# First layer of a position-dependent convolution on two column halves of the matrix array, and edge taps of a 3x3 convolution on seven rows

## The chip, the cores and the metric

The kernel runs on one core of one Trainium2 chip. The metric is the time of one execution on the device in microseconds (us). Five engines work side by side, each through its own queue in order: TensorE (PE in the profile, its weight loads PEld), VectorE (DVE), ScalarE (ACT), GpSimd (POOL) and SyncE (SP, which issues the transfers). Semaphores order them among each other.

## What is computed

Input `x` is 16 images of 256 channels, 56 x 56 pixels, fp32. Two layers, each `x = x + layer(group_norm(x))`:

```python
# layer 0, xn = _gn(x): a 3x3 filter for every pixel and group of 16 channels
t = relu(bn(einsum('bchw,oc->bohw', xn, w1)))          # 256 -> 64 channels: the "first layer"
weight = einsum('bchw,oc->bohw', t, w2) + b2           # 64 -> 9 taps x 16 groups
x = x + (weight * patches(xn)).sum(axis=taps)          # 9 shifted copies of xn
# layer 1: a 3x3 convolution, 256 -> 256 channels, weights scale * sign(w), padding 1
x = x + conv3x3(_gn(x), scale * sign(w))
```

## The kernel before

Channels lie on 128 partitions, two to a partition (`KT = 2`, index `t`). An image is cut into seven blocks of eight rows (`NB = 7`, `ROWS = 8`); a row is stored 57 wide (`WP`), so that a block is 456 columns (`WIDE`) and a tap of the 3x3 window is a shifted slice (`tap_of`). Images run one after the other, images 2 to 15 in a hardware loop of two images a turn. A step (image `n`, block `j`, in the order `j` = 0 to 6) does on each engine, in an order written out by hand in `step`, part of several things at once:

- The first layer for the next block (`hidden`, L922): the normalised image `XN` in fp32 times `W1`, two matmuls (one for each `t`) of 456 columns into the PSUM bank HID. The 64 hidden channels stand twice in `W1`, so partitions 0 to 63 and 64 to 127 of the result are the same. In the trace an fp32 matmul is two records, two passes.
- ScalarE (`hidden`, L494) makes the fp16 activations `T` from all 128 partitions (L499), and in place in PSUM the same activations times 2048 of partitions 64 to 127 (L503). VectorE (`low_activations`, L719) subtracts one from the other (L723) and leaves in the upper half of `T` what fp16 lost. So `T` holds high parts below, low parts above.
- TensorE makes from `T` the three weight tiles of a block (`weight_tile`, L939), ScalarE (L510) and VectorE (L729) split them into high and low parts `WZ`, and TensorE spreads them over the channels (`broadcast`, L954, three matmuls of 32 rows each into banks BCAST to BCAST + 2), row of taps by row of taps.
- VectorE multiplies with the shifted `XN` (L695, L697, L699, L702, L710), GpSimd adds the products (L425), VectorE adds the last one and the mean (L716).
- Layer 1 for an earlier block (`convolve`, L962; `conv_block`): block `j - 2` of image `n - 1` in step `j` of image `n`, and for `j` = 0 and 1 blocks 5 and 6 of image `n - 2`. So block 0 is convolved in a step 2 and block 6 in a step 1. It is 72 fp16 matmuls of 456 columns (two output halves `o` x two `t` x nine taps `k` x high and low part `h`), cut into pieces of 6, 12, 8, 18, 14 and 14 between the other work. Its input `HL` is made by ScalarE (L521, L527) and VectorE (L737), its residual is added by VectorE (L744).

The order on TensorE in a step: broadcast of tap row 0, `hidden` of the next block, 6 convolution matmuls, weight tile 2 of this block, 12, broadcast of row 1, 8, weight tile 0 of the next block, 18, broadcast of row 2, 14, weight tile 1 of the next block, 14. The first broadcast of a step waits until L716 of the step before is done; the second and third wait for the products of the row before. The first nine blocks have no convolution yet; there TensorE adds half of the products (L997). The last image's layer 1 is computed at the end in another way (L1075). ScalarE also sums values and squares for both group normalisations (L454), for the next image in steps 0 to 3. VectorE turns the sums into a scale and bias for layer 1's normalisation in step 1 and for the next image in step 4.

Of the kernel before, what the change touches and what calls it, by code (L numbers as in the profile page):

```python
# [26 lines left out]
ALU = mybir.AluOpType  # L27
ACT = mybir.ActivationFunctionType

P = 128  # L30
KT = 2
# [3 lines left out]
NB = H // ROWS  # L35
PIX = H * W
HP = H + 2
WP = W + 1
WIDE = ROWS * WP
FLAT = HP * WP + 4  # L40
TAPS = 9
MID = 64
# [6 lines left out]
LOSCALE = 2048.0  # L49
# [9 lines left out]
def later(value):  # L59

    return not isinstance(value, int) or value > 0
# [10 lines left out]
def program(nc, x, w1t, bn, w2t, b2_rows, conv_w, tap_sel, group_avg, identity, half_scale, low_mask, out):  # L72
# [23 lines left out]
    with ExitStack() as ctx:  # L96
        def sb(name, shape, dt=F32):
            return ctx.enter_context(nc.sbuf_tensor(name, shape, dt))

        def sem(name):  # L100
            return ctx.enter_context(nc.semaphore(name))
# [4 lines left out]
        XN = sb("XN", [P, KT, FLAT])  # L106
        HL = sb("HL", [P, 2, KT, FLAT], F16)
        PROD = sb("PROD", [P, TAPS - 1, KT, WIDE])
        T = sb("T", [P, 2, WIDE], F16)
        WH = sb("WH", [TPT * WROWS, 2, WIDE], F16)  # L110
        WZ = sb("WZ", [TPT * WROWS, 2, WT, WIDE], F16)
        CW = sb("CW", [P, KT, TAPS, KT * P], F16)
        W1 = sb("W1", [P, KT, 2 * MID])
        W2 = sb("W2", [P, 2, TAPS * WROWS], F16)
        B2 = sb("B2", [TPT * WROWS, 3, WT])
        SEL = sb("SEL", [TPT * WROWS, TPT, P], F16)
# [4 lines left out]
        BNF = sb("BNF", [P, 9])  # L121
# [17 lines left out]
        PS = ctx.enter_context(nc.psum_tensor("PS", [P, 8, 512], F32))  # L139

        HID, WTILE, BCAST, UP, CONV = 0, 1, 2, 5, 6
# [23 lines left out]
        u_ready = sem("u_ready")  # L165
        t_ready = sem("t_ready")
# [63 lines left out]
        def inner(j):  # L230

            return slice(WP * (1 + ROWS * j) + 1, WP * (1 + ROWS * (j + 1)) + 1)

        def tap_of(j, k):
            di, dj = divmod(k, 3)
            start = WP * (ROWS * j + di) + dj
            return slice(start, start + WIDE)

        def pixels(ap):

            return ap.rearrange("p t (r c) -> p t r c", c=WP)[:, :, :, 0:W]
# [25 lines left out]
        def norm_block(im, j):  # L267

            if j < NB - 2:
# [15 lines left out]

        x_half = [X[:, b, :, :].rearrange("p t s -> p (t s)").bitcast(F16) for b in range(2)]
        per_chunk = [2 * NP * KT * (WP * n + 2) for _, n in CHUNKS]
        MIXED = [x_half[q % 2][:, begin:begin + per_chunk[q]].rearrange("p (h i t s) -> p h i t s", h=2, i=NP, t=KT)
                 for q, begin in enumerate((0, 0, 0, per_chunk[1]))]
# [28 lines left out]
        def _(sp):  # L318
# [8 lines left out]
            for i in range(2 * KT):  # L327
                t, half = divmod(i, 2)
                part = slice(half * PIX // 2, (half + 1) * PIX // 2)
                sp.dma_start(X[:, 0, t, part], x_dram[0, :, t, part]).then_inc(first_loaded[i], 16)  # L330
            for dst, src in ((GAVG[:, :], group_avg), (W1[:, :, :], w1t), (BN[:, :], bn), (W2F[:, :], w2t),
                             (B2[:, 0, :], b2_rows), (SEL[:, :, :], tap_sel), (HSC[:, :], half_scale), (MASK[:, :], low_mask),
# [113 lines left out]
        def _(act):  # L446
# [47 lines left out]
            def hidden(g, buf):  # L494

                act.wait_ge(hidden_done, g + 1)
                if later(g - 1):
                    act.wait_ge(tile_done, (g - 1) * WT)
                act.activation(T[:, buf, :], PS[:, HID, 0:WIDE], ACT.Relu, bias=BNF[:, 5:6], scale=BNF[:, 8:9]  # L499
                               ).then_inc(u_ready, 1)  # L500
                low = PS[MID:P, HID, 0:WIDE]
                act.wait_ge(u_ready, 2 * g + 1)
                act.activation(low, low, ACT.Relu, bias=BNF[MID:P, 7:8], scale=BNF[MID:P, 6:7]).then_inc(u_ready, 1)  # L503

            def high(g, i, buf):

# [46 lines left out]
            normalise(0, 0, 1)  # L553
            act.wait_ge(consts_ready, BN_SETUP)
            hidden(0, 0)
            act.wait_ge(consts_ready, SETUP)
            act.wait_ge(border_ready, 2)
# [3 lines left out]
            def step(im):  # L561
                for j in range(NB):
                    nxt = next_block(im, j)
                    if nxt:
                        n, parity, b = nxt
                        g, buf = n * NB + b, (parity + b) % 2
                        hidden(g, buf)
# [60 lines left out]
        def _(dve):  # L628
# [51 lines left out]
            def shifted(j, k, count=1, step=1):  # L680

                one = XN[:, :, tap_of(j, k)]
                return bass.AP(one.tensor, one.offset, [list(one.ap[0]), [step, count], list(one.ap[1]), list(one.ap[2])])
# [6 lines left out]
            def products(g, parity, j, row):  # L690

                dve.wait_ge(bcast_done, g * WT + row + 1)
                slots_free(g, row)
                if row == 0:
                    dve.tensor_tensor(PROD[:, 0:3, :, :], weights(0, 3), shifted(j, 0, 3), ALU.mult).then_inc(prod_done, 3)  # L695
                elif row == 1:
                    dve.tensor_tensor(PROD[:, 3:6:2, :, :], weights(3, 2, 2), shifted(j, 3, 2, 2), ALU.mult  # L697
                                      ).then_inc(prod_done, 2)
                    dve.scalar_tensor_tensor(out=PROD[:, 4, :, :], in0=weights(4)[:, 0, :, :], scalar=BACK[:, parity, 0:1],  # L699
                                             in1=XN[:, :, tap_of(j, 4)], op0=ALU.add, op1=ALU.mult).then_inc(prod_done, 1)  # L700
                else:
                    dve.tensor_tensor(PROD[:, 6:8, :, :], weights(6, 2), shifted(j, 6, 2), ALU.mult).then_inc(prod_done, 2)  # L702

            def last_product(g, j):

                if not early(g):
                    dve.wait_ge(prod_done, g * TAPS + SUMS)
                elif g > 0:
                    dve.wait_ge(added, g * SUMS)
                dve.tensor_tensor(LAST if early(g) else LAST_TAP, weights(8)[:, 0, :, :], XN[:, :, tap_of(j, 8)], ALU.mult  # L710
                                  ).then_inc(prod_done, 1)
# [6 lines left out]

            def low_activations(g, buf):  # L719

                dve.wait_ge(u_ready, 2 * g + 2)
                low = T[MID:P, buf, :]
                dve.scalar_tensor_tensor(out=low, in0=low, scalar=-LOSCALE, in1=PS[MID:P, HID, 0:WIDE],  # L723
                                         op0=ALU.mult, op1=ALU.add).then_inc(t_ready, 1)

            def low_rows(g, i, buf):

# [29 lines left out]
            for piece in range(PIECES):  # L757
                t, quarter = divmod(piece, PIECES // KT)
                if quarter % 2 == 0:
# [4 lines left out]
                                         op0=ALU.mult, op1=ALU.mult, accum_out=PART[:, 0, 1, piece:piece + 1]  # L764
# [21 lines left out]
            setup(dve.tensor_scalar(B2[:, 1, :], B2[:, 0, :], WSCALE, None, ALU.mult), 14)  # L786
            setup(dve.tensor_scalar(B2[:, 2, :], B2[:, 1, :], MASK[:, :], None, ALU.mult))
            low_activations(0, 0)
            low_rows(0, 0, 0)
            low_rows(0, 1, 0)  # L790
# [8 lines left out]
            def step(im):  # L799
                n, parity = im.n, im.parity  # L800
                for j in range(NB):
# [11 lines left out]
                    if nxt:  # L813
                        low_activations(next_g, buf)
# [106 lines left out]
        def _(pe):  # L921
            def hidden(n, b):  # L922

                g = n * NB + b
                pe.wait_ge(xn_ready, g + 1)
                if later(g):
                    pe.wait_ge(t_ready, g)
                for t in range(KT):
                    ins = pe.matmul(PS[:, HID, 0:WIDE], W1[:, t, :], XN[:, t, inner(b)], start=t == 0, stop=t == KT - 1)  # L929
                ins.then_inc(hidden_done, 1)  # L930

            def weight_tile(g, i, buf):
# [23 lines left out]

            tile_order = [(t, k, h) for t in range(KT) for k in range(TAPS) for h in range(2)]
            conv_order = [(o, t, k, h) for o in range(KT) for t, k, h in tile_order]  # L960

            def convolve(n, b, begin, end):  # L962

                for o, t, k, h in conv_order[begin:end]:
                    first, last = (t, k, h) == tile_order[0], (t, k, h) == tile_order[-1]
                    if first and o == 0 and isinstance(n, int) and (n, b) == (0, 0):
                        pe.wait_ge(last_ready, EARLY)
                    if first and o == 0:
                        pe.wait_ge(low_ready, (n * NB + min(b + 1, NB - 1) + 1) * KT)
                    if first and later((n * NB + b) * KT + o - 1):  # L970
                        pe.wait_ge(final_done, (n * NB + b) * KT + o - 1)
                    ins = pe.matmul(PS[:, CONV + o, 0:WIDE], CW[:, t, k, P * o:P * (o + 1)], HL[:, h, t, tap_of(b, k)],  # L972
                                    start=first, stop=last)
                    if last:
                        ins.then_inc(conv_done, 1)
# [26 lines left out]
            group_average(0, 0)  # L1002
            pe.wait_ge(chain[0], 3)
            hidden(0, 0)
            pe.wait_ge(consts_ready, SETUP)
            weight_tile(0, 0, 0)
            weight_tile(0, 1, 0)

            def step(im):
                n, parity = im.n, im.parity  # L1010
                for j in range(NB):
# [13 lines left out]
                    if c:  # L1025
                        convolve(c[0], c[2], 0, 6)
                    if im.here:
                        weight_tile(g, 2, buf)
                    if c:
                        convolve(c[0], c[2], 6, 18)  # L1030
# [107 lines left out]
```

## Time and profile before

| | |
|---|---|
| median of 3 runs | 2127.07 us (2125.91 to 2128.99) |
| profiled execution | 2127.5 us, of which its span is 2125.7 |
| granted TensorE clock, mean | 0.996 of 2.4 GHz |
| TensorE busy | 2057.0 us, 97% |
| VectorE busy | 1833.5 us, 86% |
| GpSimd busy | 1659.5 us, 78% |
| ScalarE busy | 1224.7 us, 58% |

The share of busy time is an average over stages. Matmuls overlap in the array, so the busy time of TensorE is longer than what it streams; how far apart two matmuls start tells more than how long one lasts. Idle time stands in the time line in brackets, with what ended it.

### The profile page before, as it was taken

What the parts mean: (1) busy time and instruction counts of PE and PEld (TensorE: products, weight loads), DVE (VectorE), ACT (ScalarE), POOL (GpSimd) and SP (SyncE); (2) the same over time, 40 slices, a digit from 0 to 9 for tenths busy, and PEclk for the clock granted to TensorE, in tenths of its full rate; (3) what the DMA queues carried; (4) which work ended last, traced back from release to release, by engine and by line L of the source; (5) the groups of instructions that cost most, each with busy time, mean ns of one, the idle gap of its engine ahead of it and who ended that gap; (6) DMA issues with size and microseconds to landing.
All of it is one profiled execution on the core that took longest, in us unless ns stands there. A gap on an engine that the chain in (4) does not pass through costs nothing.

```text
span 2125.7 us, 31869 instructions
## 1 busy us (share of the span) xinstructions
PE 2057.0 (97%) x10284; PEld 979.8 (46%) x10284; DVE 1833.5 (86%) x2028; ACT 1224.7 (58%) x2001; POOL 1659.5 (78%) x789
## 2 busy tenths in 40 slices
PE   4779999999999999999999999999999999999999
PEld 2334444444444444444444444444444444444455
DVE  6988888888888888898888888888888888889866
ACT  6657465665656557565565646556565665644431
POOL 4767888788887888888788888888888788888861
PEclk9989999999999999999999999999999999999999
DMA  4100202002020200202002020200202001000011
GB/s 175 61 1 18 87 27 86 19 27 89 27 88 27 86 30 27 87 27 87 26 21 87 27 89 27 87 27 27 89 27 87 27 34 75 32 22 23 27 44 53
DMA packets 36154, 108.06 MB, mean 51 GB/s; under 512 B 2960, under 2 KB 30704, under 8 KB 31984
## 3 DMA queue, kind: packets, MB, share of 16 engines
q1 hardware_dynamic: 35952, 105.62, 12.9%
q8 instruction: 96, 1.57, 0.3%
q14 instruction: 106, 0.87, 0.1%
HBM read 54.23 MB, written 51.38 MB: 50 GB/s over the span
## 4 chain that ended last, share of the span: by engine, by line
PE 82%; DVE 8%; issue 5%; ACT 4%; DMA 0%; SPq 0%; DVEq 0%; ACTq 0%; POOL 0%; POOLq 0%
PE PS L972 61%; PE PS L929 7%; PE PS L939 5%; PE PS L954 4%; PE PS L1075 3%; ACT JUNK_X L454 2%; DVE WZ L729 1%; PE PS L997 1%; DVE HL L737 1%; DVE PROD L697 1%; DVE PROD L695 1%; ACT PS L521 1%; DVE PROD L702 1%; ACT WH L510 1%; DVE PROD L699 0%
## 5 line engine op out<-in xcount | busy, mean ns | idle before, releaser
L972 PE MATMUL PS<-HL,CW 128*128 128x456 f16 x7560 | 1562.1, 356 | 5.6 <-DVE HL L737 4.5
L425 POOL TENSOR_TENSOR X<-X,PROD 128x912 f32<-128x912 f32 x618 | 1311.5, 2122 | 119.8 <-DVE PROD L697 49.7
L972 PEld LDWEIGHTS PS<-HL,CW 128*128 128x128 f16 x7560 | 714.6, 97 | 757.0 <-issue 97.2
L510 ACT ACTIVATE WH<-PS,B,MASK 96x456 f16<-96x456 f32 x336 | 243.7, 725 | 334.6 <-PE PS L939 327.8
L454 ACT ACTIVATE JUNK_X<-X 128x784 f16<-128x784 f32 (+1 forms) x464 | 410.9, 888 | 10.5 <-POOL X L425 10.5
L425 POOL TENSOR_TENSOR X<-PROD 128x912 f32<-128x912 f32 x103 | 219.1, 2128 | 213.7 <-DVE PROD L695 213.7
L695 DVE TENSOR_TENSOR PROD<-PS,XN 128x2736 f32<-128x2736 f32 x112 | 336.5, 3004 | 49.2 <-PE PS L954 46.3
L702 DVE TENSOR_TENSOR PROD<-PS,XN 128x1824 f32<-128x1824 f32 x112 | 230.3, 2057 | 84.6 <-PE PS L954 62.4
L499 ACT ACTIVATE T<-PS,BNF 128x456 f16<-128x456 f32 x112 | 81.9, 731 | 360.6 <-PE PS L929 360.6
L697 DVE TENSOR_TENSOR PROD<-PS,XN 128x1824 f32<-128x1824 f32 x112 | 230.0, 2053 | 44.8 <-PE PS L954 30.4
L729 DVE SCALAR_TENSOR_TENSOR WZ<-PS,B,WH 96x456 f16<-96x456 f32 x336 | 228.5, 680 | 22.3 <-ACT WH L510 21.7
L929 PE MATMUL PS<-XN,W 128*128 128x456 f32 x448 | 204.4, 578 | 4.7 <-ACT XN L491 4.1
L939 PE MATMUL PS<-T,W 128*96 128x456 f16 x672 | 187.3, 360 | 16.4 <-DVE WZ L729 13.0
L521 ACT ACTIVATE PS<-X,NORM_UP 128x448 f32<-128x448 f32 x210 | 151.6, 722 | 78.5 <-DVE HL L737 52.2
L744 DVE SCALAR_TENSOR_TENSOR X<-PS,CSC,X 128x448 f32<-128x448 f32 x210 | 142.5, 679 | 10.9 <-PE PS L972 6.8
L737 DVE TENSOR_TENSOR HL<-PS,HL 128x448 f16<-128x448 f32 x210 | 129.9, 618 | 22.9 <-ACT PS L521 22.9
L954 PE MATMUL PS<-WZ,SEL 32*128 32x456 f16 x1008 | 124.2, 362 | 23.1 <-DVE PROD L695 17.5
L699 DVE SCALAR_TENSOR_TENSOR PROD<-PS,BACK,XN 128x912 f32<-128x912 f32 x112 | 129.6, 1157 | 0.0
L491 ACT ACTIVATE XN<-X,NORM_UP 128x896 f32<-128x896 f32 x112 | 125.6, 1122 | 1.7 <-DVE NORM_UP L666 1.7
L716 DVE SCALAR_TENSOR_TENSOR PROD<-PS,BACK,PROD 128x912 f32<-128x912 f32 x103 | 120.3, 1168 | 3.7
L527 ACT ACTIVATE HL<-X,NORM_UP 128x896 f16<-128x896 f32 x105 | 117.9, 1123 | 0.0
L939 PEld LDWEIGHTS PS<-T,W 128*96 128x96 f16 x672 | 78.5, 123 | 80.7 <-DVE T L723 13.7
(79 smaller groups left out, 1045.2 us busy)
## 6 DMA issues: line engine op xcount, KB each, us to landing
out_dram<-X SPq DMA_DIRECT2D x111, 448.0 KB, 2.9
X<-x_dram SPq DMA_DIRECT2D x30, 1568.0 KB, 9.7
X<-x_dram SPq DMA_DIRECT2D x4, 784.0 KB, 6.4
X<-conv_w_dram SPq DMA_DIRECT2D x1, 2304.0 KB, 11.8
out_dram<-X SPq DMA_DIRECT2D x2, 224.0 KB, 1.9
X<-w2t_dram SPq DMA_DIRECT2D x1, 144.0 KB, 7.3
W<-w1t_dram SPq DMA_DIRECT2D x1, 128.0 KB, 7.8
SEL<-sel_dram SPq DMA_DIRECT2D x1, 72.0 KB, 6.7
```

What stands on the lines that cost most here:

```text
L425: pool.tensor_tensor(acc, PROD[:, 0, :, :] if i == 1 else acc, PROD[:, k, :, :], ALU.add).then_inc(added, 2 if i == 1 else 1)
L454: act.activation(junk, src, func, accum_out=PART[:, kind, h, piece:piece + 1]).then_inc(sums_ready[kind], 1)
L510: act.activation(WH[:, buf, :], PS[0:TPT * WROWS, WTILE, 0:WIDE], ACT.Identity, bias=B2[:, 2, i:i + 1], scale=MASK[:, :]).then_inc(high_re ...
L521: act.activation(pixels_of_one(PS[:, UP, 0:WIDE]), pixels_of_one(X1[:, parity, t, wide_of(b)]), ACT.Identity, bias=bias, scale=scale).then ...
L695: dve.tensor_tensor(PROD[:, 0:3, :, :], weights(0, 3), shifted(j, 0, 3), ALU.mult).then_inc(prod_done, 3)
L697: dve.tensor_tensor(PROD[:, 3:6:2, :, :], weights(3, 2, 2), shifted(j, 3, 2, 2), ALU.mult).then_inc(prod_done, 2)
L702: dve.tensor_tensor(PROD[:, 6:8, :, :], weights(6, 2), shifted(j, 6, 2), ALU.mult).then_inc(prod_done, 2)
L729: dve.scalar_tensor_tensor(out=WZ[:, buf, i, :], in0=PS[0:TPT * WROWS, WTILE, 0:WIDE], scalar=B2[:, 1, i:i + 1], in1=WH[:, (buf + i) % 2, ...
L929: ins = pe.matmul(PS[:, HID, 0:WIDE], W1[:, t, :], XN[:, t, inner(b)], start=t == 0, stop=t == KT - 1)
L939: ins = pe.matmul(PS[0:TPT * WROWS, WTILE, 0:WIDE], W2[:, h, TPT * WROWS * i:TPT * WROWS * (i + 1)], T[:, buf, :], start=h == 0, stop=h == 1)
L954: ins = pe.matmul(PS[:, BCAST + r, 0:WIDE], SEL[rows, r, :], WZ[rows, buf, row, :], start=True, stop=True)
L972: ins = pe.matmul(PS[:, CONV + o, 0:WIDE], CW[:, t, k, P * o:P * (o + 1)], HL[:, h, t, tap_of(b, k)], start=first, stop=last)
```

## The change

The first layer runs as four matmuls in place of two: for each `t`, the first 228 columns of the block (four of its eight rows) go to the 64 array columns whose results land on partitions 0 to 63, and the last 228 to the 64 columns for partitions 64 to 127. `W1` holds the 64 hidden channels once. ScalarE then makes the high parts in two instructions, each from one half of the partitions into partitions 0 to 63 of `T`, and the scaled activations in one instruction over all 128 partitions and 228 columns. VectorE makes the low parts in two instructions, which read the high parts on partitions 0 to 63 and write partitions 64 to 127. The counts of the semaphore `u_ready` follow (three a block in place of two).

In the convolution the taps of block 0 that look one row up and the taps of block 6 that look one row down leave out the row that lies outside of the image (399 columns in place of 456), and the taps run in the order 3, 0, 1, 2, 6, 7, 8, 4, 5, so that the first and the last are of full width.

```diff
-        W1 = sb("W1", [P, KT, 2 * MID])
+        W1 = sb("W1", [P, KT, MID])
...
+        CONV_TAPS = (3, 0, 1, 2, 6, 7, 8, 4, 5)
+
+        def inside(b, k):
+
+            di = k // 3
+            return slice(WP if (b, di) == (0, 0) else 0, WIDE - WP if (b, di) == (NB - 1, 2) else WIDE)
+
+        PART_WIDE = WIDE // 2
+
+        def units(half):
+            return slice(MID * half, MID * (half + 1))
+
+        def columns(half):
+            return slice(PART_WIDE * half, PART_WIDE * (half + 1))
...
-                act.activation(T[:, buf, :], PS[:, HID, 0:WIDE], ACT.Relu, bias=BNF[:, 5:6], scale=BNF[:, 8:9]
-                               ).then_inc(u_ready, 1)
-                low = PS[MID:P, HID, 0:WIDE]
-                act.wait_ge(u_ready, 2 * g + 1)
-                act.activation(low, low, ACT.Relu, bias=BNF[MID:P, 7:8], scale=BNF[MID:P, 6:7]).then_inc(u_ready, 1)
+                for half in range(2):
+                    part = units(half)
+                    act.activation(T[0:MID, buf, columns(half)], PS[part, HID, 0:PART_WIDE], ACT.Relu,
+                                   bias=BNF[part, 5:6], scale=BNF[part, 8:9]).then_inc(u_ready, 1)
+                both = PS[:, HID, 0:PART_WIDE]
+                act.wait_ge(u_ready, 3 * g + 2)
+                act.activation(both, both, ACT.Relu, bias=BNF[:, 7:8], scale=BNF[:, 6:7]).then_inc(u_ready, 1)
...
-                dve.wait_ge(u_ready, 2 * g + 2)
-                low = T[MID:P, buf, :]
-                dve.scalar_tensor_tensor(out=low, in0=low, scalar=-LOSCALE, in1=PS[MID:P, HID, 0:WIDE],
-                                         op0=ALU.mult, op1=ALU.add).then_inc(t_ready, 1)
+                dve.wait_ge(u_ready, 3 * g + 3)
+                for half in range(2):
+                    ins = dve.scalar_tensor_tensor(out=T[MID:P, buf, columns(half)], in0=T[0:MID, buf, columns(half)], scalar=-LOSCALE,
+                                                   in1=PS[units(half), HID, 0:PART_WIDE], op0=ALU.mult, op1=ALU.add)
+                ins.then_inc(t_ready, 1)
...
-                    ins = pe.matmul(PS[:, HID, 0:WIDE], W1[:, t, :], XN[:, t, inner(b)], start=t == 0, stop=t == KT - 1)
+                    for half in range(2):
+                        ins = pe.matmul(PS[units(half), HID, 0:PART_WIDE], W1[:, t, :], XN[:, t, inner(b)][:, columns(half)],
+                                        start=t == 0, stop=t == KT - 1)
...
-            tile_order = [(t, k, h) for t in range(KT) for k in range(TAPS) for h in range(2)]
+            tile_order = [(t, k, h) for t in range(KT) for k in CONV_TAPS for h in range(2)]
...
-                    ins = pe.matmul(PS[:, CONV + o, 0:WIDE], CW[:, t, k, P * o:P * (o + 1)], HL[:, h, t, tap_of(b, k)],
+                    rows = inside(b, k)
+                    ins = pe.matmul(PS[:, CONV + o, rows], CW[:, t, k, P * o:P * (o + 1)], HL[:, h, t, tap_of(b, k)][:, rows],
                                     start=first, stop=last)
```

## Rows read from the trace of the kernel before

**Rows 1.** The page: busy time of each engine; shares of the chain that ended last.
```profile
PE 2057.0 (97%) x10284; PEld 979.8 (46%) x10284; DVE 1833.5 (86%) x2028; ACT 1224.7 (58%) x2001; POOL 1659.5 (78%) x789
...
PE 82%; DVE 8%; issue 5%; ACT 4%; DMA 0%; SPq 0%; DVEq 0%; ACTq 0%; POOL 0%; POOLq 0%
```

**Rows 2.** Groups by line and shape: busy us, mean ns of one, idle before.
```profile
L499 ACT ACTIVATE T<-PS,BNF 128x456 f16<-128x456 f32 x112 | 81.9, 731 | 360.6 <-PE PS L929 360.6
L503 ACT ACTIVATE PS<-PS,BNF 64x456 f32<-64x456 f32 x112 | 77.9, 695 | 3.7
...
L723 DVE SCALAR_TENSOR_TENSOR T<-T,PS 64x456 f16<-64x456 f16 x112 | 70.9, 633 | 8.0 <-ACT PS L503 4.4
...
L895 DVE SCALAR_TENSOR_TENSOR X<-PS,CSW,X 128x448 f32<-128x448 f32 x30 | 19.0, 677 | 13.3 <-PE PS L1075 13.3
...
L895 DVE SCALAR_TENSOR_TENSOR X<-PS,CSW,X 128x224 f32<-128x224 f32 x10 | 4.1, 448 | 3.4 <-PE PS L1075 3.4
```

**Rows 3.** Time line of TensorE, image 8, step 5: start us, duration us, instruction.
```profile
1108.49 0.37 PE L954 MATMUL PS<-WZ,SEL 32*128 32x456 f16 x3
1108.79 1.80 PE L929 MATMUL PS<-XN,W 128*128 128x456 f32 x4
1110.42 1.32 PE L972 MATMUL PS<-HL,CW 128*128 128x456 f16 x6
...
1116.62 3.64 PE L972 MATMUL PS<-HL,CW 128*128 128x456 f16 x18
1120.18 0.37 PE L954 MATMUL PS<-WZ,SEL 32*128 32x456 f16 x3
...
1126.38 0.37 PE L954 MATMUL PS<-WZ,SEL 32*128 32x456 f16 x3
```

**Rows 4.** Time line of TensorE's weight loads, first layer in the next step.
```profile
1126.68 0.30 PEld L929 LDWEIGHTS PS<-XN,W 128*128 128x128 f32 x2 [0.20 <-issue]
1127.17 0.19 PEld L929 LDWEIGHTS PS<-XN,W 128*128 128x128 f32 x1 [0.19 <-issue]
1127.55 0.19 PEld L929 LDWEIGHTS PS<-XN,W 128*128 128x128 f32 x1 [0.20 <-issue]
```

**Rows 5.** Time line of TensorE in the tail: matmuls of 456, then of 228 columns.
```profile
2108.57 4.79 PE L1075 MATMUL PS<-X,CW 128*128 128x456 f16 x24
2113.19 2.52 PE L1075 MATMUL PS<-X 128*128 128x228 f16 x24
2115.55 2.52 PE L1075 MATMUL PS<-X,CW 128*128 128x228 f16 x24
```

**Rows 6.** Time line of TensorE, image 8, steps 1 and 2.
```profile
1035.44 0.37 PE L954 MATMUL PS<-WZ,SEL 32*128 32x456 f16 x3
...
1053.91 0.37 PE L954 MATMUL PS<-WZ,SEL 32*128 32x456 f16 x3 [0.23 <-DVE PROD L716]
...
1056.36 1.33 PE L972 MATMUL PS<-HL,CW 128*128 128x456 f16 x6 [0.35 <-DVE HL L737]
...
1072.44 0.37 PE L954 MATMUL PS<-WZ,SEL 32*128 32x456 f16 x3
```

**Rows 7.** Time line of VectorE, image 8, steps 1, 2 and 5.
```profile
1036.10 3.01 DVE L695 TENSOR_TENSOR PROD<-PS,XN 128x2736 f32<-128x2736 f32 x1 [0.67 <-PE PS L954]
...
1052.60 1.17 DVE L716 SCALAR_TENSOR_TENSOR PROD<-PS,BACK,PROD 128x912 f32<-128x912 f32 x1
1054.98 0.69 DVE L729 SCALAR_TENSOR_TENSOR WZ<-PS,B,WH 96x456 f16<-96x456 f32 x1 [1.21 <-ACT WH L510]
...
1069.44 0.63 DVE L737 TENSOR_TENSOR HL<-PS,HL 128x448 f16<-128x448 f32 x1 [0.68 <-ACT PS L521]
...
1071.13 1.17 DVE L716 SCALAR_TENSOR_TENSOR PROD<-PS,BACK,PROD 128x912 f32<-128x912 f32 x1
...
1120.76 2.06 DVE L702 TENSOR_TENSOR PROD<-PS,XN 128x1824 f32<-128x1824 f32 x1 [0.89 <-PE PS L954]
```

**Rows 8.** Time line of TensorE in an early block, image 0: the second broadcast.
```profile
60.81 0.37 PE L954 MATMUL PS<-WZ,SEL 32*128 32x456 f16 x3 [1.85 <-DVE PROD L695]
```

More of the change, by code:

```diff
@@ L1119 @@
         "x_dram": x.reshape(B, C, PIX),
-        "w1t_dram": np.ascontiguousarray(np.concatenate([w1t, w1t], axis=2)),
+        "w1t_dram": np.ascontiguousarray(w1t),
         "bn_dram": np.ascontiguousarray(np.concatenate([bn, bn], axis=0)),
```

## Prediction, made before the change was run

> **What bounds the kernel now.** I read the busy times and the chain that ended last first: TensorE is busy 97% of the span and 82% of that chain; VectorE has 86%, ScalarE 58% [rows 1]. A share is no proof, so I went on to the time line of TensorE over one block in mid-run, image 8, step 5 [rows 3]. A step runs from one broadcast that is followed by the first layer (L929) to the next: 1108.49 to 1126.38, 17.89 us, and each section begins where the one before has streamed out. No idle time is named, so in such a step TensorE alone sets the time: 72 convolution matmuls, three weight tiles, three broadcasts, and the first layer, which holds it from 1108.79 to 1110.42, 1.63 us. VectorE waits 0.89 us for TensorE in the same step [rows 7], so there is room behind it.
>
> Then I looked for steps where this is not so. Steps 1 and 2 of an image are longer (1035.44 to 1053.91, then to 1072.44). In step 1 VectorE has the second normalisation and four residual halves besides its usual work and runs from L695 at 1036.10 to the end of L716 at 1053.77 with hardly a pause; the next broadcast waits for that L716 (0.23 us) and the convolution after it for L737 (0.35 us idle) [rows 6, 7]. That L737 in turn stands behind a ScalarE wait of 1.21 us. The end of step 2 is similar: L737 waits 0.68 us for ScalarE, and L716 behind it ends at 1072.30, just before the broadcast at 1072.44 [rows 6, 7]. So steps 1 and 2 hang on VectorE and ScalarE in part, and steps 0, 3, 4, 5 and 6 on TensorE. In the first nine blocks, before the convolution starts, the second broadcast waits 1.85 us for L695 [rows 8]: there the first layer is hidden.
>
> **The first layer on column halves.** Removed: two fp32 matmuls per block, which are four passes of 456 columns. From one pass to the next it takes 0.38 us (1127.17 to 1127.55); the first takes 0.49 (1126.68 to 1127.17), so 0.11 us of its weight load lies bare [rows 4]. 0.11 + 4 x 0.38 = 1.63, the segment of [rows 3]. Added: four fp32 matmuls, so eight passes of 228 columns, 0.19 us each, each with a load of 64 columns. In a row that is again 1.54 us: the change pays only if the halves stream at the same time. No row shows two column tiles of the array together. The nearest shows row tiles: three broadcast matmuls of 32 rows take 0.37 us together, and a single full one 1.32 - 5 x 0.192 = 0.36 [rows 3]; I take it that column tiles run side by side likewise. A sentence by itself, from the Trainium skill, "TensorE: Matmul & The Clock Gate", section "Part 3: Packing small matmuls — row/col tiling": three column tiles together are given there as 2.38 times as fast as one after the other; no run here shows it.
>
> The order matters. One matmul issues its two passes before the next begins, so the queue holds A1 A2 B1 B2 A1 A2 B1 B2 (A and B the halves). If matmuls start in order, A2 waits for A1, B1 starts with A2, B2 runs with the next A1, and so on: five half passes in place of eight, 5 x 0.192 = 0.96 us. To it I add 0.08 for the first load (half of 0.11 at least, all of it at most), 0.04 for loads of the other half that are not ready when both start (between 0 and 3 x 0.05), and a change of the array's division when the full-width convolution follows. Today none stands there, but one stands ahead of each broadcast: 18 matmuls of 0.192 are 3.46 us, and the section from 1116.62 to 1120.18 takes 3.56 [rows 3, 5]: 0.11 us. New segment: 0.96 + 0.08 + 0.04 + 0.11 = 1.19, a gain of 0.44 us a step (0.32 to 0.48 within this case).
>
> Where does it count? In steps 0 (14 images), 3, 4 and 5 (15 each) and 6 (14): 73 steps. 73 x 0.44 = 32.1 us off. In step 2 it is worth nothing: the convolution there waits for L737 anyway [rows 6]. In step 1 the chain over VectorE keeps its length, so nothing too, nor in the nine early blocks.
>
> **The edge taps.** Of block 0 and of block 6 of each image, 24 of the 72 matmuls lose 57 columns. Matmuls of 456 columns follow at 4.62 / 24 = 0.192 us, those of 228 at 2.36 / 24 = 0.098 [rows 5], so 57 columns are 0.0236 us. Over 15 images and 48 matmuls that is 17.0 us if all of it counted. But block 0 is convolved in step 2 and block 6 in step 1, the two that TensorE does not set alone. In step 2 the convolution starts when L737 lets it; of the short matmuls 12 lie in the first 26, ahead of the weight tile that releases ScalarE, and 12 behind it, where ScalarE's statistics and L737, L716 end last [rows 7]. So 12 x 0.0236 x 15 = 4.2 us count. Step 1: none. The last image that is convolved this way has its block 6 in the tail, where TensorE runs dense: 24 x 0.0236 = 0.6. Together 4.8 us off; the new order of the taps only puts a full-width tap first and costs nothing.
>
> **VectorE and ScalarE.** L723 (0.633 us) becomes two instructions of 228 columns. From L895, 448 columns cost 0.677 and 224 cost 0.448 [rows 2]: a half of L723 is 0.40 to 0.45 us, two 0.72 to 0.90 when the ends overlap; I take 0.14 us more. What they read now lies on other partitions than what they write; no row shows such a shift, so its price is between nothing and that of the instruction again (0.63); I take nothing, as the number of elements is the same. On the five TensorE steps the 0.89 us of waiting covers it [rows 7]; without that cover it would be 0.14 a step. In step 1 (14 images) and the nine early blocks it counts: 23 x 0.14 = 3.2 us on. ScalarE has L499 and L503, 0.731 + 0.695 [rows 2], and gets three of half width. Each lies between half of 0.73 and all of it, together 1.1 to 2.2 us; I take 1.55. Queued behind them is L510 of the running block; what needs it, the third broadcast and the next block's weight tile, comes more than 4 us later, and ScalarE is idle 42% of the time. The wait on the own first two steps was there before in kind. W1's smaller load is at the start and worth nothing.
>
> **Sum.** -32.1 - 4.8 + 3.2 = -33.7 us on the profiled execution's 2127.5 (span 2125.7 and 1.8 around it): 2093.8. It lies 0.4 above the median of 2127.07, so I say 2094.
>
> **The rivals.** (1) The halves pair up fully, if the two passes of a matmul are issued alternately: four half passes, 0.77 + 0.08 + 0.11 = 0.96, a gain of 0.67; 73 x 0.67 + 1.6 gives 2077. For it: three row tiles start together. Against: each fp32 matmul shows as two passes in a row. (2) The side engines take part of it: TensorE's step falls to 17.45 while the chain from weight tile over ScalarE's statistics to L716 is just behind in step 3 as in step 2, or the shift over partitions costs VectorE the full 0.63 more. Losing 30 steps (3 and 4) costs 13 us: 2107; the shift at full price costs 23 x 0.63 = 14 more: 2108. Against: that chain starts at TensorE's own weight tile, behind the first layer, and moves with it. (3) The halves do not overlap: then the change does not do what it says, 8 x 0.192 + 0.08 + 0.11 = 1.73, 0.10 more than now: 73 x 0.10 - 1.6 gives 2133. It turns slower from a segment of 1.63 on. For it: no row of this kernel shows column tiles together. (4) No overlap and every load bare: a load of 64 columns exposes half of 0.11, so 8 x (0.192 + 0.053) + 0.11 = 2.07, 0.44 more a step: 2127.5 + 32.1 - 1.6 = 2158, the case on the slow side. Against: today's loads between passes start while a matmul on the same rows streams, and passes still follow at 0.38 [rows 4]. The same page of the Trainium skill, Part 3, speaks for it: it says that a load passes under a running matmul only if it goes to another row group, and both halves use all rows; by that rule the time would be that of (4). The trace disagrees, since those loads share all rows [rows 4].
>
> **How the numbers follow.** Forecast 0.52, (1) 0.08, (2) 0.15, (3) 0.17, (4) 0.06, other 0.02. The time is the forecast's, 2094. The range, 2076 to 2134, takes in (1) to (3) and leaves out (4), the far side of (1) and the rest, about 0.12. About 0.2%, 4.3 us, is what a measurement can tell from no change. Faster: the forecast, (1) and (2), 0.75. (3) lies on the upper border, 0.10 within and 0.07 beyond it; with (4) and the rest, slower is 0.15.
>
> **What would show it.** The segment from L929 to L972 in a mid-run step: near 1.2 us for the forecast, 0.96 for (1), 1.7 or more for (3) and (4). Matmul records of the two halves that start within a few ns of each other, or one after the other. Steps 0 and 3 to 6 near 17.45 us; steps 1 and 2 about as long as before, step 2 shorter by 0.3. VectorE's wait ahead of L702 still above 0.5 us. L723's two parts together near 0.8 us. I am wrong if the halves queue, or if the steps shrink less than the segment: then the row of what TensorE waits for names who took it.

## The result and the profile after

The changed kernel takes 2093.34 us (2092.05 to 2094.46), against 2127.36 for the kernel before: a ratio of 0.9836, 95% interval [0.9824, 0.9848]. The profiled execution has 2093.03, span 2091.2. Forecast were 2094 and a range of 2076 to 2134. The time agrees to 0.7 us, but by luck: as the rest shows, terms behind it were far off and cancelled.

The page of the changed kernel: busy times, the granted clock in 40 slices, the chain that ended last. The last line is the clock of the kernel before.

```profile
PE 1979.9 (95%) x10732; PEld 958.1 (46%) x10732; DVE 1847.9 (88%) x2140; ACT 1234.9 (59%) x2113; POOL 1660.4 (79%) x789
...
PEclk9889999999999999999999999999999999999999
...
PE 71%; DVE 13%; ACT 7%; issue 6%; POOL 2%; DMA 0%; SPq 0%; ACTq 0%; DVEq 0%; POOLq 0%
...
PEclk9989999999999999999999999999999999999999
```

Beside [rows 1], TensorE's share of the chain fell from 82% to 71% and VectorE's rose from 8% to 13%. The clock row has eights in the second and third slice, where the kernel before has one in the third alone; that is the first surprise.

The lines that the change touches, groups by line and shape (busy us, mean ns of one, idle before):

```profile
L950 PE MATMUL PS<-XN,W 128*64 128x228 f32 x896 | 112.6, 372 | 4.1 <-ACT XN L508 4.1
...
L995 PE MATMUL PS<-HL,CW 128*128 128x399 f16 x720 | 150.4, 339 | 0.0
...
L518 ACT ACTIVATE T<-PS,BNF 64x228 f16<-64x228 f32 x224 | 120.2, 536 | 285.6 <-PE PS L950 282.7
...
L742 DVE SCALAR_TENSOR_TENSOR T<-T,PS 64x228 f16<-64x228 f16 x224 | 87.4, 390 | 7.0 <-ACT PS L522 2.0
```

And the time line of TensorE in image 8, step 5, which answers to [rows 3]:

```profile
1097.11 0.37 PE L976 MATMUL PS<-WZ,SEL 32*128 32x456 f16 x3
1097.41 0.99 PE L950 MATMUL PS<-XN,W 128*64 128x228 f32 x8
1098.33 1.33 PE L995 MATMUL PS<-HL,CW 128*128 128x456 f16 x6
...
1102.60 1.72 PE L995 MATMUL PS<-HL,CW 128*128 128x456 f16 x8
1104.36 0.59 PE L961 MATMUL PS<-T,W 128*96 128x456 f16 x2
...
1114.54 0.37 PE L976 MATMUL PS<-WZ,SEL 32*128 32x456 f16 x3
```

The segment of the first layer, 1097.41 to 1098.33, is 0.92 us in place of 1.63. Eight passes of 228 columns take about what four of that length take one after the other. That could also be eight passes in a row at twice the rate, so here is the time line of 1097.42 to 1097.64 alone:

```profile
1097.41 0.41 PE L950 MATMUL PS<-XN,W 128*64 128x228 f32 x2
```

Two passes are under way within it and no third begins: the records start in pairs, 6 or 7 ns apart, and the pairs follow at 0.24, 0.20 and 0.19 us. So two passes stream at the same time, all the way. The weight tile at 1104.36 comes 1.76 us after the eight matmuls ahead of it began, where 8 x 0.192 = 1.54 would do; that is VectorE, below.

Step lengths, worked out from the time line as the distance of the first broadcasts, means over images 2 to 15 (step 6: 2 to 14), in us:

| step | before | changed | early_full | mixed_moved | mixed_filler_moved |
|---|---|---|---|---|---|
| start to block 10 | 183.7 | 195.8 | 185.7 | 189.9 | 182.5 |
| 0 | 18.05 | 17.35 | 18.51 | 17.35 | 17.35 |
| 1 | 18.45 | 18.61 | 18.61 | 18.45 | 18.45 |
| 2 | 18.48 | 18.48 | 18.24 | 18.17 | 18.17 |
| 3 | 18.00 | 17.30 | 17.29 | 17.29 | 17.29 |
| 4 | 18.02 | 17.32 | 17.32 | 17.32 | 17.32 |
| 5 | 17.89 | 17.40 | 17.40 | 17.42 | 17.40 |
| 6 | 18.03 | 17.33 | 17.36 | 17.39 | 17.36 |

Before to changed: steps 0, 3 and 4 give 14 x 0.70 each, step 5 14 x 0.49, step 6 13 x 0.70, image 1 another 4 x 0.70 = 2.8; step 1 takes 14 x 0.16, the start takes 12.1, the tail gives 0.6. Step 2 gives nothing in sum: 0.29 less in ten images and 1.27 less in image 15, but 1.4 more in each of three. The sum is -48.2 + 2.2 + 12.1 - 0.6 = -34.5, and 2125.7 - 2091.2 = 34.5.

**Where the start lost 12 us.** Image 0 of the changed kernel, TensorE in block 3, then the stretch 26 to 125 us (busy time of TensorE, its weight loads, VectorE, ScalarE, GpSimd; granted clock; DMA) and a short one inside the slow additions:

```profile
74.65 0.99 PE L950 MATMUL PS<-XN,W 128*64 128x228 f32 x8
75.57 0.59 PE L961 MATMUL PS<-T,W 128*96 128x456 f16 x2
78.68 0.37 PE L976 MATMUL PS<-WZ,SEL 32*128 32x456 f16 x3 [2.53 <-DVE PROD L714]
80.23 0.96 PE L961 MATMUL PS<-T,W 128*96 128x456 f16 x2 [1.17 <-DVE WZ L749]
80.99 5.68 PE L1020 MATMUL PS<-PROD,X 128*128 128x456 f32 x8
```

```profile
26.00:125.00 99.00, 74.66 (x238) 32.15 (x236) 79.50 (x79) 60.62 (x108) 55.00 (x27) 0.86 0.09 33
...
79.50:85.50 6.00, 5.27 (x8) 2.59 (x9) 4.22 (x4) 4.27 (x10) 3.38 (x3) 0.50 0.00 0
```

The wait for L695 (now L714), 1.85 us in [rows 8], is 2.53: the shorter first layer turned into waiting, as foreseen. But then the clock is granted at 0.50, its level of 1.2 GHz, and the eight passes of the fp32 additions take 5.68 us. In the kernel before they took 3.22 us in five of the first seven blocks; its clock fell too, but later, from block 5 on:

```profile
76.17 3.22 PE L997 MATMUL PS<-PROD,X 128*128 128x456 f32 x8
...
28.00:125.00 97.00, 74.11 (x230) 32.12 (x230) 87.10 (x79) 64.59 (x110) 61.86 (x32) 0.95 0.09 34
```

VectorE waits behind the additions (ahead of L721 3.3 us in this block, 0.5 before). Blocks 0 to 9 took 155.7 us before and 169.3 after.

**Steps 1 and 2**, TensorE in image 8, beside [rows 6], and the clock right behind:

```profile
1032.05 0.59 PE L961 MATMUL PS<-T,W 128*96 128x456 f16 x2 [1.07 <-DVE WZ L749]
...
1042.54 0.37 PE L976 MATMUL PS<-WZ,SEL 32*128 32x456 f16 x3 [0.66 <-DVE PROD L735]
...
1044.98 2.24 PE L995 MATMUL PS<-HL,CW 128*128 128x456 f16 x6 [1.15 <-DVE HL L757]
...
1062.47 0.37 PE L976 MATMUL PS<-WZ,SEL 32*128 32x456 f16 x3 [0.33 <-DVE PROD L735]
```

```profile
1045.20:1048.40 3.20, 3.20 (x10) 1.47 (x9) 3.15 (x3) 0.91 (x3) 0.50 (x1) 0.50 0.03 5
```

What the change saves here TensorE waits. The wait ahead of the second step's first broadcast went from 0.23 to 0.66, and that is the short taps' doing; the wait ahead of the weight tile (1.07) and the one for L757 (0.35 became 1.15) are the halves', nearly all of it. The same place with the short taps alone and with the halves alone, from two of the experiments below (edges_only, then halves_only):

```profile
1050.81 0.37 PE L961 MATMUL PS<-WZ,SEL 32*128 32x456 f16 x3 [0.66 <-DVE PROD L723]
...
1046.96 0.37 PE L976 MATMUL PS<-WZ,SEL 32*128 32x456 f16 x3 [0.24 <-DVE PROD L735]
...
1049.41 0.36 PE L995 MATMUL PS<-HL,CW 128*128 128x456 f16 x1 [1.16 <-DVE HL L757]
```

After these waits the clock is at 0.50 in three of the 14 images, and step 2 takes 19.9 in place of 18.24 there. The other images have the same waits and no fall, so the waits make room for a fall and do not fix it; what decides I did not find.

### The profile page after: what moved, and what is told of

The parts are those of the page before. It is cut to its first block, busy times and chain, and to the rows that moved or that the text cites. A ratio compares the mean times of both kernels' runs of the same rounds, so it can differ in the third digit from the quotient of the medians.

```text
span 2091.2 us, 32905 instructions
## 1 busy us (share of the span) xinstructions
PE 1979.9 (95%) x10732; PEld 958.1 (46%) x10732; DVE 1847.9 (88%) x2140; ACT 1234.9 (59%) x2113; POOL 1660.4 (79%) x789
## 4 chain that ended last, share of the span: by engine, by line
PE 71%; DVE 13%; ACT 7%; issue 6%; POOL 2%; DMA 0%; SPq 0%; ACTq 0%; DVEq 0%; POOLq 0%
PE PS L995 54%; PE PS L961 5%; ACT JUNK_X L471 4%; DVE PROD L714 4%; PE PS L976 4%; PE PS L950 3%; PE PS L1098 3%; POOL X L442 2%; DVE WZ L749 1%; DVE HL L757 1%; PE PS L1020 1%; ACT PS L540 1%; DVE PROD L716 1%; DVE PS L729 1%; DVE PROD L735 1%
## 5 line engine op out<-in xcount | busy, mean ns | idle before, releaser
L995 PE MATMUL PS<-HL,CW 128*128 128x456 f16 (+1 forms) x7560 | 1551.2, 354 | 18.2 <-DVE HL L757 15.0
L714 DVE TENSOR_TENSOR PROD<-PS,XN 128x2736 f32<-128x2736 f32 x112 | 336.4, 3004 | 46.5 <-PE PS L976 38.1
L721 DVE TENSOR_TENSOR PROD<-PS,XN 128x1824 f32<-128x1824 f32 x112 | 230.1, 2055 | 76.1 <-PE PS L976 48.4
L518 ACT ACTIVATE T<-PS,BNF 64x228 f16<-64x228 f32 x224 | 120.2, 536 | 285.6 <-PE PS L950 282.7
L749 DVE SCALAR_TENSOR_TENSOR WZ<-PS,B,WH 96x456 f16<-96x456 f32 x336 | 228.4, 680 | 22.5 <-ACT WH L529 22.0
L961 PE MATMUL PS<-T,W 128*96 128x456 f16 x672 | 192.3, 369 | 31.0 <-DVE WZ L749 27.8
L757 DVE TENSOR_TENSOR HL<-PS,HL 128x448 f16<-128x448 f32 x210 | 129.8, 618 | 24.8 <-ACT PS L540 24.8
L950 PE MATMUL PS<-XN,W 128*64 128x228 f32 x896 | 112.6, 372 | 4.1 <-ACT XN L508 4.1
```

The lines of the kernel that those rows point to most:

```text
L749: dve.scalar_tensor_tensor(out=WZ[:, buf, i, :], in0=PS[0:TPT * WROWS, WTILE, 0:WIDE], scalar=B2[:, 1, i:i + 1], in1=WH[:, (buf + i) % 2, ...
L950: ins = pe.matmul(PS[units(half), HID, 0:PART_WIDE], W1[:, t, :], XN[:, t, inner(b)][:, columns(half)], start=t == 0, stop=t == KT - 1)
L961: ins = pe.matmul(PS[0:TPT * WROWS, WTILE, 0:WIDE], W2[:, h, TPT * WROWS * i:TPT * WROWS * (i + 1)], T[:, buf, :], start=h == 0, stop=h == 1)
L995: ins = pe.matmul(PS[:, CONV + o, rows], CW[:, t, k, P * o:P * (o + 1)], HL[:, h, t, tap_of(b, k)][:, rows], start=first, stop=last)
```

## The experiments

My theory after the result: (a) the halves pair fully, worth 0.71 us a step; (b) the early blocks and three steps 2 lose by the clock, because TensorE waits there; (c) the edge taps count in step 2 and the tail alone. Rivals: the issue order makes the gain, the side engines make the early loss, the edge taps count everywhere.

**halves_only.** The changed kernel without its edge taps.

```diff
-        CONV_TAPS = (3, 0, 1, 2, 6, 7, 8, 4, 5)
+        CONV_TAPS = range(TAPS)
...
-            return slice(WP if (b, di) == (0, 0) else 0, WIDE - WP if (b, di) == (NB - 1, 2) else WIDE)
+            return slice(0, WIDE)
```

> The changed kernel with all taps at full width, so only the column halves are left of the change. My theory: the edge taps count in step 2 (0.29 us, 15 times) and in the tail (0.6), so this one takes 4.9 us more than the changed kernel: 2098. Rival: all 720 short matmuls count, 17 us: 2110. Second rival: the edge taps count nowhere: 2093.

2095.13 us, ratio 0.9846 [0.9831, 0.9861]; the interval overlaps that of the changed kernel, and it falls short of the 2098 of my theory. So by time alone this run tells only that 17 us is excluded. By step lengths it tells more: block 10 begins at 197.7, so the early loss comes with the halves; steps 2 take 18.5 in images 2 to 14, 0.28 more than an undisturbed 18.24, but none has a fall of the clock, which cost the changed kernel 5 us. The halves carry nearly the whole change.

**edges_only.** The kernel before with the short taps alone (the two helpers and the two lines of `convolve` from the diff above).

> The kernel before with the short edge taps alone. My theory: 4.8 us off, 2122.5, all of it in steps 2 and the tail; step 1 keeps its 18.45 us because VectorE sets it. Rival: all short matmuls count, 2110. Second rival: nothing, 2127.

2123.85 us, ratio 0.9979 [0.9970, 0.9988]: 4.5 us off, between 2.6 and 6.4. Step 2 fell from 18.48 to 18.18, 4.2 us in all, and the tail by 0.6; step 1 stayed at 18.44. The theory holds: of 17 us of shorter streaming about 4.5 reach the end.

**half_by_half.** The two matmuls of one half are issued before those of the other.

```diff
-                for t in range(KT):
-                    for half in range(2):
+                for half in range(2):
+                    for t in range(KT):
```

> The changed kernel with the two matmuls of the first half issued before the two of the second half. If TensorE starts matmuls strictly in the order of issue and two run together only when neighbours in that order use different column halves, seven of the eight half passes stand one behind the other: the segment is about 7 x 0.19 + 0.16 = 1.5 us in place of 0.92, and 73 steps lose 0.58 each: 2136. If the queue sorts them itself, or the gain isn't from running together, the segment stays at 0.92 and the time at 2093.

2094.97 us, 0.9841 [0.9820, 0.9861]. The segment is as short as in the changed kernel, and the stretch 1100.15 to 1100.36 alone (last line) shows a pair again:

```profile
1100.13 1.00 PE L950 MATMUL PS<-XN,W 128*64 128x228 f32 x8
1101.06 1.33 PE L995 MATMUL PS<-HL,CW 128*128 128x456 f16 x6
...
1100.13 0.42 PE L950 MATMUL PS<-XN,W 128*64 128x228 f32 x2
```

0.93 us. So the order in the program isn't what pairs the passes; a strict order, on which my five half passes rested, would have given 1.5. How they get side by side, and that a pair is one pass of each half, the trace doesn't tell, as its records don't name the half.

**early_full.** Blocks 0 to 9 have the first layer and its activations in the old form (full width), all others the new.

```diff
+        def full_width(n, b):
+            return isinstance(n, int) and n * NB + b <= EARLY
...
+                if full_width(n, b):
+                    for t in range(KT):
+                        ins = pe.matmul(PS[:, HID, 0:WIDE], W1[:, t, :], XN[:, t, inner(b)], start=t == 0, stop=t == KT - 1)
+                    ins.then_inc(hidden_done, 1)
+                    return
```

> The changed kernel with the first layer of blocks 0 to 9 at full width as before, and on halves from block 10 on. My theory: in the early blocks the shorter first layer only lets TensorE wait longer, its clock then falls to 1.2 GHz again and again, and the additions of products there take twice as long; with the old form the early blocks are back at 13.6 us each, image 1's step 3 starts at 184 in place of 196 us, and the time is 2081. Rival: the early blocks are slower because VectorE's low parts are two instructions now: 9 x 0.16 off, 2092.

2094.14 us, 0.9841 [0.9826, 0.9856]: no gain. But the early blocks did what was expected, block 10 begins at 185.7 in place of 195.8. A new loss ate it: step 0 of images 4, 6, 8, 10 and 12 took 19.7 to 21.7 us. TensorE there, in image 8:

```profile
1003.93 0.37 PE L996 MATMUL PS<-WZ,SEL 32*128 32x456 f16 x3 [0.44 <-issue]
1004.23 0.60 PE L970 MATMUL PS<-XN,W 128*64 128x228 f32 x3
1007.10 0.74 PE L970 MATMUL PS<-XN,W 128*64 128x228 f32 x5 [2.27 <-issue]
```

It stops for 2.27 us between two matmuls of one group, with no semaphore between them ("issue" in brackets: the profile shows nothing that it waited for). These are the first steps after the hardware loop jumps back. The loop holds images 2 to 13, six turns; images 14 and 15 are written out behind it, not in it as I wrote above. So it jumps back five times, and each time is hit. In images 4 and 8 the clock falls as well (0.69 from 1007.10 to 1010.30), which makes 21.7 of 20.0. The old form takes 20 matmuls out of the program ahead of the loop. I count entries, that is, TensorE's records in the trace (passes, weight loads, waits): a matmul in fp32 has two passes and two loads, so that the loop begins 80 entries earlier, after 1721 in place of 1801.

**early_filler.** The changed kernel with unread matmuls where TensorE waits in image 0.

```diff
+            def filler(g, buf, count):
+
+                if isinstance(g, int) and g < NB:
+                    for _ in range(count):
+                        pe.matmul(PS[0:TPT * WROWS, UP, 0:WIDE], W2[:, 0, 0:TPT * WROWS], T[:, buf, :], start=True, stop=True)
...
                         weight_tile(g, 2, buf)
+                        filler(g, buf, 10)
...
                         broadcast(g, buf, 1)
+                        filler(g, buf, 4)
```

> The changed kernel with matmuls added whose results nobody reads: in the seven blocks of image 0, ten behind weight tile 2 and four behind the second broadcast, where TensorE waits for VectorE. They do no work for the result. If the early loss is the clock, it stays at 2.4 GHz in image 0, blocks 1 to 6 fall from 15.1 to 18.6 us to about 13.7 (18.6 for block 5), and the time to 2084. If the early loss comes from the side engines or from the column halves themselves, the added matmuls change nothing or cost time: 2093 or more.

2085.23 us, 0.9786 [0.9769, 0.9802], 8 us faster than the changed kernel by doing more. The additions ahead of the block from above, its filler, and the stretch:

```profile
74.94 3.22 PE L1026 MATMUL PS<-PROD,X 128*128 128x456 f32 x8
...
84.05 2.09 PE L969 MATMUL PS<-T,W 128*96 128x456 f16 x10
86.75 0.37 PE L982 MATMUL PS<-WZ,SEL 32*128 32x456 f16 x3 [0.61 <-DVE PROD L714]
```

```profile
26.00:125.00 99.00, 90.15 (x364) 42.30 (x363) 89.08 (x87) 66.18 (x118) 63.05 (x32) 0.97 0.09 33
```

The clock is 0.97 in place of 0.86, the additions take 3.22 us again, and blocks 1 to 4 take 13.74 to 14.36 us in place of 15.06 to 16.56. Block 10 begins at 184.4 in place of 195.8; five slow steps 2 in place of three take 3.4 of it back. The early loss is the clock. The other profiles agree: block 10 begins at 195.8 to 198.8 in the four kernels with halves and no such filler, at 180.8 to 184.4 in the three with it, and at 181.3 to 189.9 in the six of the old form. So the old form does not hold the clock by itself either.

**mixed.** Full width also in blocks 2 and 3 of every image, that is in steps 1 and 2, where the halves gain nothing (`return b in (2, 3) or (...)`).

> The changed kernel with the first layer at full width in blocks 0 to 9 and in every image for blocks 2 and 3, that is in steps 1 and 2, and on halves elsewhere. My theory: in steps 1 and 2 VectorE and ScalarE set the time, so the full width costs nothing there, takes the 0.17 us for VectorE's second instruction off step 1, and fills the wait that let the clock fall in step 2 of three images: 2093.3 - 12.1 (early) - 5.1 (three falls) - 14 x 0.17 = 2074. Rival: the halves gain in steps 1 and 2 too: 28 x 0.71 = 20 us lost, 2101 less what the early blocks give, 2089.

2090.84 us, 0.9825 [0.9811, 0.9839]. Steps 1 are back at 18.45 and no step 2 is slow, as expected; but step 0 of five images takes 19.1 to 21.3, the loss of early_full again, 13.5 us in all.

**early_full_moved, mixed_moved.** Both with 20 unread matmuls of 8 columns in image 0, so that the loop begins as far into TensorE's program as in the changed kernel (entry 1801), or nearly (1792 in mixed_moved, which has 8 entries fewer in image 1).

```diff
+                    for _ in range(3 if g < NB - 1 else 2):
+                        pe.matmul(PS[0:MID, UP, 0:8], W1[:, 0, 0:MID], XN[:, 0, inner(j)][:, 0:8], start=True, stop=True)
```

> The kernel with full width in blocks 0 to 9, plus 20 tiny matmuls of 8 columns in image 0 whose results nobody reads (three a block, in a wait for VectorE). They only move the start of the hardware loop in TensorE's program by the 80 entries that the full width takes away. In early_full, step 0 of images 4, 6, 8, 10 and 12, the first after the loop's jump back, took 19.7 to 21.7 us in place of 17.35, with 2.3 us idle in the middle of the first layer and nothing that it waited for. If that is the place of the loop in the program, step 0 is back at 17.35 in all images and 16 us go: 2078. If it has to do with the full width itself, nothing changes: 2094.

> The mixed kernel (full width in blocks 0 to 9, and in steps 1 and 2 of all images) with the same 20 tiny matmuls. If the place of the loop cost it 13.6 us in step 0 (19.1 to 21.3 in five images), it takes 2077; if not, 2091.

2084.65 us (2074.02 to 2090.17) and 2075.86 us, ratios 0.9776 [0.9752, 0.9801] and 0.9751 [0.9736, 0.9766]. Step 0 is 17.35 in all images of both. The first missed its 2078: its profile has five slow steps 2, and its runs spread over 16 us, from 2090.17 at a mean granted clock of 0.987 to 2074.02 at 0.997. The second, in which no step 2 is slow, came within 1.2 us of its 2077; the run that was profiled is its slowest, 2081.68, with block 10 at 189.9.

**mixed_filler, mixed_filler_moved, after_moved.** The filler in image 0 with full width in steps 1 and 2; the same with 4 tiny matmuls more; and, as the counter-test, the changed kernel with 44 tiny matmuls ahead of its loop.

> Column halves in the early blocks with the unread filler matmuls of early_filler, full width in steps 1 and 2 of the images from 1 on, halves elsewhere. By the theory that the clock and VectorE's second instruction are all that is lost: early_filler's 2085.2, less five falls of the clock in step 2 (1.7 us each), less 14 x 0.16 in step 1: 2074.5, provided that the start of the loop falls well; with a bad place of the loop 10 to 16 us more.

> The mixed_filler kernel (halves and unread filler matmuls in image 0, full width in steps 1 and 2 of the other images) with four more tiny matmuls that nobody reads, 16 entries of TensorE's program, so that its loop starts as far in as that of early_filler, where step 0 was clean. If the loop's place cost mixed_filler the 15 us in step 0 of five images, they go: 2091.5 - 15 = 2076, or 2071 when the early blocks fall as in mixed_filler's profile. If not, 2091.

> The changed kernel itself with 44 tiny matmuls in image 0 that nobody reads, 176 entries, so that its loop starts about where that of mixed_filler did (1977 to 1981 entries in). If the place alone decides, step 0 of some images takes 2 to 4 us longer although the first layer is the changed kernel's in every step: 10 to 16 us in all, 2103 to 2109 less what the tiny matmuls give back in the early blocks by holding the clock (at most 10). If the stall needs full-width steps, step 0 stays at 17.35 and the time between 2083 and 2094.

mixed_filler took 2091.46 us, with 19.7 to 21.9 in five steps 0. With the loop 16 entries further on it took 2073.06 us (2071.73 to 2073.73), ratio 0.9736 [0.9723, 0.9750]: the fastest version, 20 us faster than the changed kernel. And after_moved took 2107.43 us, 0.9895 [0.9879, 0.9910], slower than the changed kernel by 14, with 19.7 to 21.7 in five steps 0. So the stall follows the place of the loop in the program, not the form of the first layer. Starts at 1682, 1792, 1801 and 1997 entries were clean, at 1713, 1721, 1977 and 1981 not.

The time lines say where it stops. Step 0 of image 8 in mixed, mixed_filler and after_moved:

```profile
1004.28 0.98 PE L970 MATMUL PS<-XN,W 128*64 128x228 f32 x7
1006.97 0.35 PE L970 MATMUL PS<-XN,W 128*64 128x228 f32 x1 [1.70 <-issue]
...
998.14 0.41 PE L970 MATMUL PS<-XN,W 128*64 128x228 f32 x1
1001.17 0.99 PE L970 MATMUL PS<-XN,W 128*64 128x228 f32 x7 [2.62 <-issue]
...
1017.25 0.60 PE L950 MATMUL PS<-XN,W 128*64 128x228 f32 x3
1019.84 0.74 PE L950 MATMUL PS<-XN,W 128*64 128x228 f32 x5 [2.00 <-issue]
```

From the loop's start to the stop TensorE has begun the three broadcast matmuls and 7, 1 and 3 passes of the first layer, in early_full 3; with a load for each that is 20, 8, 12 and 12 entries. Added to the starts (1713, 1981, 1977, 1721) the stop lies at entry 1733 in mixed and early_full and at 1989 in the other two, 256 entries further. In the clean kernels the next such place comes 51 to 248 entries behind the loop's start, and the first turn, which no jump precedes, is clean everywhere. The page also lists a DMA queue of the kind "instruction" with 16 KB a packet, here in early_full:

```profile
q8 instruction: 102, 1.67, 0.3%
```

In each of the 20 stalls a packet of this queue starts 0.3 to 0.9 us behind the loop's first broadcast, and TensorE goes on 1.1 to 1.6 us after that packet has ended.

## Why the prediction was right, and where its working was not

**The first layer.** Forecast 1.19 us, measured 0.92. The step that failed is "if matmuls start in order": half_by_half shows that the order doesn't bind. The right case was my rival (1), to which I gave 0.08, with its four half passes, 0.96. The first load and the switch were about right: the pairs' starts leave 0.05 and 0.10 for them, not 0.08 and 0.11. Rivals (3) and (4) are out.

With (4) goes what the Trainium skill says in "TensorE: Matmul & The Clock Gate", Part 3, of loads: that one passes under a running matmul only for another row group. Here both halves use all rows, and the eight passes with their loads are through in 0.92 us. The same Part also lets a load into a background weight buffer go ahead; the traces can't tell whether these loads do.

**Which steps count.** Right: steps 0, 3, 4 and 6 fell by the whole segment, 0.70, and steps 1 and 2 gained nothing from it. In step 5 only 0.49 of it arrived. I had taken VectorE's wait of 0.89 us ahead of L702 for room enough, and that wait is used up:

```profile
1102.20 0.79 DVE L742 SCALAR_TENSOR_TENSOR T<-T,PS 64x228 f16<-64x228 f16 x2
1103.02 0.68 DVE L764 SCALAR_TENSOR_TENSOR X<-PS,CSC,X 128x448 f32<-128x448 f32 x1
1103.62 0.68 DVE L749 SCALAR_TENSOR_TENSOR WZ<-PS,B,WH 96x456 f16<-96x456 f32 x1
...
1108.99 2.04 DVE L721 TENSOR_TENSOR PROD<-PS,XN 128x1824 f32<-128x1824 f32 x1
```

L721, the former L702, has no idle time ahead of it, where my sign was "still above 0.5 us". L749 ends at 1104.30, and the weight tile waits for it until 1104.36. Together these steps gave 48.2 us, not 32.1.

**The edge taps.** Forecast 4.8, measured alone 4.5 (2.6 to 6.4), by the steps named.

**VectorE.** Forecast 0.14 us, measured 0.16 (2 x 0.390 and a gap, against 0.633), and step 1 is 0.16 longer. Reading from other partitions than those written cost nothing that shows: 0.390 is below the 0.40 taken from plain rows. ScalarE's three came to 2 x 0.536 + 0.51 = 1.58, against 1.55 estimated.

**What was missing.** I put the early blocks at "hidden, no gain" and priced them with 1.3 us. They cost 13.6. The rows showed that TensorE waits there; that its clock would fall I did not ask, although the kernel before is at 0.85 from 104 to 160 us. Nor did I see it in step 2 (three times 1.7). The steps saved 16.1 us more than forecast; the start cost 10.8 more (12.1 against 1.3) and step 2 another 5. These cancelled, and that the time came out right is luck. Two small slips stand in the working besides: 2093.8 less 0.4 is 2093.4, not 2094, and the chances outside of the range come to at least 0.15, not 0.12. That mixed_moved takes 2075.9, near the 2077 of rival (1), bears rival (1) out only roughly, as it is another kernel: its full width spares it the 0.16 in step 1.

## What to carry to other kernels

On the engine that sets the time, a shorter step is worth its length only where that engine was not about to wait anyway; where it was, the added wait can slow its clock for the work that follows, and the long form, or matmuls that nobody reads, can then be the faster one. So ask of each stage not only who ends last but how long TensorE then stands still. And when an edit changes how much program lies ahead of a hardware loop, look at the first step after the jump before judging the edit.

## What the runs showed of the hardware that was not expected

Issued to two column halves of 64, the fp32 passes streamed in pairs, each at its full rate: eight passes in four times 0.192 us and 0.15 around them, in either order of issue. A loop's jump back cost TensorE no standing still, or 1.4 to 2.6 us of it, in some turns with the clock at 1.2 GHz behind it, by where the loop begins in the program; moving it by 16 entries was worth 18 us of 2091. The stop came 8 to 20 entries behind the loop's start, always at one of two places 256 entries apart, and ended 1.1 to 1.6 us after a packet of the queue of the kind "instruction". That TensorE waits there for the next piece of its program fits all of this; the profile names no releaser, so it is not shown outright.
